# Attention stage of a two-layer model on one core: q and k split in high and low halves, two heads stacked on 128 rows, scores begun per half of a batch, first pass over three banks

## What was changed

The q and k projections are split in a high and a low fp32r half (ScalarE writes the high one with the bias, VectorE the rest), stored, and stacked as three slots of 16 rows per head and one slot of 16 bias rows, so that a head takes 64 rows and two heads 128. The product of the halves is scaled by 0.25 in the exponential. Projections, stores and loads are made per quarter (half of the features of one batch), and scores begin when the first quarter is stacked. The loads of the stack and of the maxima are issued by GpSimd. The first pass fills banks 5, 6 and 7 in turn; a fill of the first two query blocks holds two heads and is reduced in one instruction, so a group of four heads has 12 fills instead of 16. The turned maxima and the turned-back outputs take their turn in the same ring. The maxima are sent as two fp32 halves. The copy of the output moves from VectorE to ScalarE, the sum of x and the output bias to GpSimd; and the expert weights of slots 0 to 4 are loaded between the maxima of groups 3 to 7.

The diff, cut to its core:

```diff
+        with ExitStack() as only_a:
+            made = sets(only_a, [
+                ("PROJ_high", 0, [B * QT, S]), ("PROJ_low", 4096, [B * QT, S]),
+                ("QS", 21504, [H // 2, T]), ("KS", 29696, [H // 2, T]), ("MAX_HL", 42496, [2, 2 * P])])
+        PROJ_HL = [made[f"PROJ_{n}"] for n in HL]
+        QK_STACK = [made["QS"], made["KS"]]
+        MAX_HL = made["MAX_HL"][0:4 * QT, :, :].rearrange("p i (q n) -> p i q n", q=2)
...
-        QK6 = [cut(21504 + 8192 * w, 8192, BF16) for w in range(2)]
+        STACK_ROWS = [[t[s:P:4, :, :] for s in range(4)] for t in QK_STACK]
...
+        SLOT_PARTS = [[0, 0, 1], [0, 1, 0]]
+        BIAS_SLOT = 3
+        MAX_ROW = 4 * 4 + BIAS_SLOT
+        PROJ = [(c, j, w) for c in range(B) for j in range(2) for w in range(2)]
+        PROJ_BANK = [0, 1, 2, 3, 1, 2, 3, 4]
+        V_BANK = [4, 0, 0, 1]
+
+
+        FILLS = [(0, (0, 2)), (0, (1, 3)), (1, (0, 2)), (1, (1, 3)), (2, (0,)), (2, (1,)), (2, (2,)),
+                 (2, (3,)), (3, (0,)), (3, (1,)), (3, (2,)), (3, (3,))]
+        N_FILLS = len(FILLS)
+        FIRST_FILLS = 2 * N_FILLS + 3
+        UNITS_A = [(G, j) for G in range(GROUPS) for j in range(QT)]
+        STEP_FILLS = 3
...
+        def ring_bank(use):
+            return 5 + RING_AT[use] % 3
...
+            def store_parts(n):
+
+                c, j, w = PROJ[n]
+                wait(sp, sem(f"parts_stored{w}"), 32 * (n // 2))
+                for x, done in ((0, "a_proj_high"), (1, "a_proj_low")):
+                    sp.wait_ge(sem(done), n + 1)
+                    sp.dma_start(scratch[w, x, j * P:(j + 1) * P, c * S:(c + 1) * S], PROJ_HL[x][:, n, :].bitcast(F32))                        .then_inc(sem(f"parts_stored{w}"), 16)
+
+            def store_maxima(k):
+                sp.wait_ge(sem("a_taken"), TAKEN["maxima", k])
+                for a in range(2):
+                    sp.dma_start(max_rows[k, a].rearrange("q x n -> x q n"),
+                                 MAX_HL[8 * a:8 * a + 8, k % 2].bitcast(F32)).then_inc(sem(f"maxima_stored{k % 2}"), 16)
...
+            for n in range(7):
+                store_parts(n)
+            store_maxima(0)
+            store_parts(7)
+            sp.dma_start(W_A[3], io["L0_attn_wo"].rearrange("(k p) n -> p k n", p=P)).then_inc(sem("w_o0"), 16)
+            sp.dma_start(X[:, :, :], io["x"].rearrange("(t p) n -> p t n", p=P)).then_inc(sem("x_in"), 16)
+            sp.dma_start(biasrow[:, 1, :], io["L0_attn_bo"].rearrange("(o n) -> o n", o=1).to_broadcast([P, D]))                .then_inc(sem("x_in"), 16)
+            store_maxima(1)
+            store_maxima(2)
+            for w in range(2):
+                sp.wait_ge(sem(f"parts_stored{w}"), 128)
+            for k in range(3, GROUPS):
+                load_experts((k - 3,))
+                store_maxima(k)
             sp.dma_start(rw0[:, :, :], io["router_w0"].rearrange("(k p) e -> p k e", p=P)).then_inc(sem("route_in"), 16)
             sp.dma_start(rc[:, :], io["route_consts"]).then_inc(sem("route_in"), 16)
-            for slot_n in range(E0 + 1):
-                gu, dn = W_B(slot_n)
-                if slot_n == 5:
-                    sp.wait_ge(sem("a_values"), 32)
-                if slot_n == 6:
-                    sp.wait_ge(sem("a_proj"), TT)
-                src_gu = io["L0_shared_gate_up"] if slot_n == 0 else io["L0_w_gate_up"][slot_n - 1]
-                src_dn = io["L0_shared_down"] if slot_n == 0 else io["L0_w_down"][slot_n - 1]
-                name = "w_shared0" if slot_n == 0 else "w_routed0"
-                sp.dma_start(gu, src_gu.rearrange("(k p) n -> p k n", p=P)).then_inc(sem(name), 16)
-                sp.dma_start(dn, src_dn.rearrange("(j p) n -> p j n", p=P)).then_inc(sem(name), 16)
+            load_experts(range(5, E0 + 1))
...
+            def load_bias_rows(c):
+                for w in range(2):
+                    pool.dma_start(STACK_ROWS[w][BIAS_SLOT][:, :, c * S:(c + 1) * S], io["a_bias"][w].bitcast(F32R))\
+                        .then_inc(sem(f"bias_rows_in{c}"), 16)
+
+            def stack(quarter):
+
+                c, j = quarter // 2, quarter % 2
+                for w in range(2):
+                    pool.wait_ge(sem(f"parts_stored{w}"), 32 * (quarter + 1))
+                    for s in range(3):
+                        pool.dma_start(STACK_ROWS[w][s][:, 4 * j:4 * j + 4, c * S:(c + 1) * S],
+                                       scratch[w, SLOT_PARTS[w][s], j * P:(j + 1) * P, c * S:(c + 1) * S]
+                                       .rearrange("(p x) t -> x p t", x=32).bitcast(F32R))\
+                            .then_inc(sem(f"stacked{quarter}"), 16)
+
+            def load_maxima(k):
+                b, g = k // 4, k % 4
+                pool.wait_ge(sem(f"maxima_stored{k % 2}"), 32 * (k // 2 + 1))
+                pool.dma_start(QK_STACK[0][MAX_ROW:P:32, 2 * g:2 * g + 2, b * S:(b + 1) * S],
+                               max_rows[k].rearrange("a q (p i) n -> (a q) p (i n)", p=2).bitcast(F32R))\
+                    .then_inc(sem(f"max_rows_in{k % 2}"), 16)
+
+            load_bias_rows(0)
...
+            stack(0)
+            stack(1)
+            load_bias_rows(1)
+            load_maxima(0)
+            stack(2)
+            stack(3)
+            load_maxima(1)
+            load_maxima(2)
+            pool.wait_ge(sem("x_in"), 32)
+            nc.gpsimd.tensor_tensor(X[:, :, :], X[:, :, :], biasrow[:, 1, :].unsqueeze(1).to_broadcast([P, TT, D]),
+                                    ALU.add).then_inc(sem("x_plus_bo"), 1)
+            for k in range(3, GROUPS):
+                load_maxima(k)
...
+            def ring_free(use):
+
+                r = RING_AT[use]
+                if r >= 3:
+                    pe.wait_ge(sem("a_taken"), TAKEN[RING[r - 3]])
+
+            def stacked(w, b, h, lo, hi):
+
+                return QK_STACK[w][64 * (h % 2):64 * (h % 2) + 64, h // 2, b * S + lo:b * S + hi]
+
+            def fill(k):
+
+                b, g, i, heads = heads_of(k)
+                w, bank, n = (i + 1) * P, ring_bank(("fill", k)), len(heads)
+                if k % N_FILLS == 0:
+                    pe.wait_ge(sem(f"stacked{2 * b + g // 2}"), 96)
+                    pe.wait_ge(sem(f"bias_rows_in{b}"), 32)
+                ring_free(("fill", k))
+
+                def scores(at):
+                    h = 4 * g + heads[at]
+                    nc.tensor.matmul(PS[:, bank, at * w:(at + 1) * w], stacked(0, b, h, i * P, w), stacked(1, b, h, 0, w),
+                                     start=at == 0, stop=False, skip_group_check=True)
+
+                scores(0)
+                if n == 2:
+                    scores(1)
+                by_head = PS[:, bank, 0:n * w].rearrange("p (h k) -> p h k", h=n)
+                ins = nc.tensor.matmul(by_head[:, :, i * P:w], identb[:, :],
+                                       maskb[:, :].unsqueeze(1).to_broadcast([P, n, P]), start=False, stop=True,
+                                       skip_group_check=True)
+                ins.then_inc(sem("a_filled"), 1)
+                if k % N_FILLS == N_FILLS - 1:
+                    turn_maxima(k // N_FILLS)
...
+            for n in range(4):
+                project(n)
+            project_v(0)
+            project_v(1)
             pe.wait_ge(sem("consts_in"), 64)
-            pe.wait_ge(sem("bias_rows_in"), 64)
-            pe.wait_ge(sem("stacked0"), 192)
+            for k in range(FIRST_FILLS):
+                fill(k)
+                if k in (2, 5, 8, 11):
+                    project(4 + k // 3)
+                if k in (14, 17):
+                    project_v(k // 3 - 2)
+            pe.wait_ge(sem("a_proj_low"), 8)
             pe.wait_ge(sem("v_copied"), 4)
-            pe.wait_ge(sem("q32_ready"), 8)
-
-            ahead = [(b, h, i) for b in range(B) for h in range(H) for i in range(QT)]
-
-            def first_pass(n):
-                for _ in range(min(n, len(ahead))):
-                    if ahead[0] == (1, 0, 0):
-                        pe.wait_ge(sem("stacked1"), 192)
-                    scores(*ahead.pop(0))
-
-            first_pass(4 * QT + 2)
-            turn_maxima(0)
-            first_pass(4 * QT)
-            turn_maxima(1)
-            first_pass(2)
-            units = [(b, g, j) for b in range(B) for g in range(4) for j in range(QT)]
-            pe.wait_ge(sem("max_rows_in0"), 16)
+            k = FIRST_FILLS
             for x in range(2):
-                scores_t(*units[0], x)
-            for u, (b, g, j) in enumerate(units):
-                G = 4 * b + g
-                if j == QT - 1 and G + 1 < GROUPS:
-                    pe.wait_ge(sem(f"max_rows_in{(G + 1) % 2}"), 16 * ((G + 1) // 2 + 1))
-                for x in range(2):
-                    if u + 1 < len(units):
-                        scores_t(*units[u + 1], x)
-                    first_pass(1)
-                if j == QT - 1 and G + 2 < GROUPS:
-                    turn_maxima(G + 2)
```

(200 more changed lines are left out.)

156 lines of the change are left out of this document (51 added, 105 removed).

## The computation

```python
q = heads(x @ wq + bq)
k = heads(x @ wk + bk)
v = heads(x @ wv + bv)
scores = einsum('bhqd,bhkd->bhqk', q, k) / sqrt(16)
bias = slopes[:, None, None] * (pos[None, :] - pos[:, None])
causal = where(pos[None, :] > pos[:, None], -inf, 0.0)
attn = softmax(scores + bias + causal, axis=-1)
out = einsum('bhqk,bhkd->bhqd', attn, v)
out = out.transpose(0, 2, 1, 3).reshape(B, S, D) @ wo + bo
x = layernorm(x + out)      # then the MoE feed-forward, a gated linear
                            # attention, and a second block with attention and MoE
```

## Baseline

| what | before |
|---|---|
| time, median of 3 (lowest, highest) | 1125.62 us (1125.31, 1127.38) |
| profiled execution: its own time, its span | 1125.8 us, 1124.0 us |
| busy: TensorE, VectorE, ScalarE, GpSimd | 975.1, 640.7, 402.9, 291.6 us |
| mean granted clock of TensorE | 0.933 |
| window 30 to 45 us: TensorE, VectorE busy; clock; DMA | 0.38, 5.13 us; 0.68; 115 GB/s |
| window 60 to 75 us: TensorE, VectorE busy; clock; DMA | 11.77, 11.46 us; 0.50; 120 GB/s |
| window 110 to 130 us: TensorE, VectorE busy; clock; DMA | 17.91, 15.29 us; 1.00; 4 GB/s |
| window 170 to 190 us: TensorE, VectorE busy; clock; DMA | 17.17, 7.05 us; 1.00; 381 GB/s |

### Its profile

The page is one execution under the profiler, slowest core; times in us unless marked ns, Lnnn a source line. Parts: engine busy times, 40 slices in busy tenths (PEclk is TensorE's granted clock), DMA queues, the critical chain, the costliest instruction groups (busy, mean ns, idle before and its releaser), DMA issues. The chain is left out here.

```text
span 1124.0 us, 15565 instructions
## 1 busy us (share of the span) xinstructions
PE 975.1 (87%) x5415; PEld 715.6 (64%) x5416; DVE 640.7 (57%) x1378; ACT 402.9 (36%) x850; POOL 291.6 (26%) x352
## 2 busy tenths in 40 slices
PE   7066987999992889868999999999999879999995
PEld 3023445666661345456888888888888668888884
DVE  5264764322224345777777777787777655444445
ACT  3003453222120432224555555545555332222222
POOL 1000000200005054532443434334340305343420
PEclk9657999799996799989999999999999899999998
DMA  9993009401113200001112111211101105434321
GB/s 258 116 153 86 4 4 370 172 24 35 41 37 119 75 1 1 28 2 38 38 40 75 39 39 38 70 44 39 38 11 38 57 3 154 128 99 131 100 71 37
DMA packets 44473, 80.05 MB, mean 71 GB/s; under 512 B 5280, under 2 KB 30096, under 8 KB 44400
## 3 DMA queue, kind: packets, MB, share of 16 engines
q1 hardware_dynamic: 40544, 73.03, 23.5%
q0 software_dynamic: 1264, 4.06, 1.0%
q10 hardware_dynamic: 2592, 2.00, 0.7%
HBM read 69.74 MB, written 9.34 MB: 70 GB/s over the span
## 5 line engine op out<-in xcount | busy, mean ns | idle before, releaser
L1552 POOL CAST WP_high<-A 128x256 fp32r<-128x256 f32 x128 | 52.9, 413 | 240.2 <-DVE rinv L1338 233.8
L1238 ACT ACTIVATE A<-PS,negmax 128x128 f32<-128x128 f32 (+3 forms) x128 | 67.7, 529 | 129.5 <-DVE negmax L1332 129.5
L1554 POOL TENSOR_TENSOR WP_low<-A,WP_high 128x256 fp32r<-128x256 f32 x128 | 98.8, 772 | 10.2
L1977 DVE TENSOR_REDUCE negmax<-PS 128x1 f32<-128x128 f32 (+3 forms) x128 | 59.0, 486 | 60.3 <-PE PS L1778 60.1
L1443 ACT ACTIVATE A<-PS 128x512 f32<-128x512 f32 x50 | 29.8, 598 | 143.3 <-PE PS L1483 143.3
L1483 PE MATMUL PS<-XT_high,W_high 128*128 128x512 f32 x200 | 79.1, 395 | 0.0
L1625 DVE TENSOR_TENSOR A<-PS,A 128x512 f32<-128x512 f32 x44 | 30.4, 692 | 85.2 <-PE PS L1483 80.8
L1483 PE MATMUL PS<-XT_low,W_high 128*128 128x512 f32 x200 | 78.6, 393 | 0.0
L1483 PE MATMUL PS<-XT_high,W_low 128*128 128x512 f32 x200 | 78.5, 393 | 0.0
L1341 DVE TENSOR_SCALAR A<-A,rinv 128x128 f32<-128x128 f32 (+3 forms) x128 | 74.8, 585 | 4.5
L1776 PE MATMUL PS<-A 128*128 128x128 bf16 (+3 forms) x128 | 42.5, 349 | 35.3 <-DMA A<-qk_parts 27.3
(11 more groups left out here) (279 smaller groups left out, 2604.7 us busy)
## 6 DMA issues: line engine op xcount, KB each, us to landing
A<-in_w_qkv SPq DMA_DIRECT2D x16, 768.0 KB, 4.4
A<-in_w_chunks SPq DMA_DIRECT2D x25, 384.0 KB, 3.3
A<-in_L_w_gate_up SPq DMA_DIRECT2D x8, 1024.0 KB, 13.3
A<-qk_parts SPq DMA_DIRECT2D x24, 256.0 KB, 14.8
A<-in_L_w_down SPq DMA_DIRECT2D x8, 512.0 KB, 12.2
A<-in_w_o SPq DMA_DIRECT2D x16, 256.0 KB, 2.6
A<-cw_rows SPq DMA_DIRECT2D x8, 512.0 KB, 4.0
qk_parts<-A SPq DMA_DIRECT2D x8, 384.0 KB, 10.9
```

Of the source, the lines that this page charges most:

```text
L1238: nc.scalar.activation(PB1[:, N % 4, 0:w], PS[:, N % 2, 0:w], ACT.Exp, bias=negmax[:, N % 8:N % 8 + 1], accum_out=rowsum[:, N % 8:N % 8 + ...
L1554: nc.gpsimd.tensor_tensor(WP[m % 2][1][:, half], raw, WP[m % 2][0][:, half].bitcast(F32), ALU.subtract)\
L1977: nc.vector.tensor_reduce(negmax0[:, b, bass.ds(QT * h + i, 1)], PS[:, 6 + i % 2, 0:(i + 1) * P], AX_X, ALU.max, negate=True).then_inc(sem ...
```

## Expected

It took the road of the q and k parts, then a ping-pong, to bound the kernel. An earlier loop start and a shorter loop gave 1125.6 - 34 - 7 = 1084.6 us; predicted 1084 us, range 1069 to 1101.

## Measured

The edit cost 3.8% of the run time.

| what | before | after |
|---|---|---|
| time, median (lowest, highest) | 1126.43 us (1125.31, 1127.38), 4 runs | 1169.51 us (1162.19, 1173.18), 4 runs |
| profiled execution: its own time, its span | 1125.8, 1124.0 us | 1169.19, 1167.1 us |
| first score | 57.70 us | 25.11 us |
| main loop: first transposed score, start of the first transpose behind the last turn back | 91.94, 178.95 us | 61.70, 220.82 us |
| busy in the loop: TensorE; granted clock | 78.45 of 86.96 us; 0.97 | 152.11 of 159.10 us; 0.60 |

The ratio is 1.038, interval [1.0356, 1.0403]: slower by 43 us.

A forecast was written before the change was run, and what follows sets the result against it.

The forecast's parts named there:

- the one for the loop: Attention main loop: fp32r costs no more than bf16, reductions shrink, engines stop alternating waits; 87 us become about 80, 7 less.
- The start: Before the main loop: fewer split operations and quarter loads; first score near 31 us, loop near 58 us, 34 us earlier.
- three quarters of the first batch's load: Ahead of the first score: this share of loading and the serial wait behind its stores go; first score 27 us earlier.
- the first fills: Between first score and main loop: 27 fills with the projections between them take about 26 us.
- The wait of 12.16 us for the maxima: TensorE ahead of the main loop: group 0's maxima travel during the first fills, so this wait goes.
- VectorE's share: Reductions in the attention stage: fall from 7.8 to 7.2 us a group of four heads.
- The way to lose that was named: GpSimd-queued slice loads amid expert weights make maxima late; six groups stall some 8 us each, 1130 us; slower: 0.03.
- the third bank: Attention loop: with it the two engines stop waiting for each other in turn; part of the 7 us less.

## Looking back

### Why the prediction was wrong

The forecast was 1084 us, 1069 to 1101 us, and 0.95 that the kernel gets faster; it took 1169.51 us against 1126.43 us.

- **The main cause.** The changed kernel feeds the score matmuls with fp32r operands of 64 rows in place of bf16 operands of 128. The loop of the attention stage grew from 87.0 to 159.1 us by it, while the granted clock of TensorE in the loop fell from 0.97 to 0.60. With nothing put back but the 128 rows (zeros in the added ones on the key side, which leaves out the odd heads' scores) the kernel took 1098.97 us, 70.5 us less; with nothing put back but bf16 it took 1103.60 and 1104.44 us, 65.5 us less, and 1123.33 and 1127.67 us in two executions at a lower clock; with both it took 1078.65 us, 90.9 us less. The two gains add up to more than both together give, which fits with each edit alone bringing most of the clock back (0.98 in the loop with 128 rows, 0.90 in the profiled execution with bf16).
- **The step that failed** is the one for the loop: "fp32r costs no more than bf16, since its 512-column matmuls start 0.23 us apart", and from it 87 us becoming about 80. The rows were read rightly, but they were of full-height matmuls of 512 columns in a row, with matmuls of one type before and behind. In the loop each fp32r score stands beside a bf16 mask matmul of 128 columns. There, with 128 rows at full clock, a fixed piece of the loop (two transposed scores of 128 columns with their masks, and a score tile of 512 columns with its mask) took 0.71 us in fp32r against 0.50 us in bf16. The fp32r load takes 201 to 209 ns against 100 to 102 ns, and the mask's load behind an fp32r score begins only 0.01 us ahead of its matmul, where behind a bf16 score it begins 0.05 to 0.21 us ahead. The Trainium skill bears on this: "TensorE: Matmul & The Clock Gate", section "Weight-path perf modes — Fast Weight Load (FWL) and DoubleRow", has the compiler's fast weight load on for 128 weights of a type other than FP32; the loads of this case, twice as long in fp32r, agree with it if fp32r counts as FP32 there.
- **Left out altogether** was the height; the forecast has no term for it. Half the rows cost 0.36 us of that same piece at full clock (1.07 against 0.71 us in fp32r, 0.86 against 0.50 us in bf16). In bf16 the traces show how: where 64-row scores and 128-row masks alternate, each weight load begins 0.01 us or less ahead of its matmul, and 0.05 to 0.21 us ahead where both have 128 rows. Ahead of the loads of the masks behind the first pass's scores the idle time was 18.4 us with 64 rows and 0.3 us with 128. The same page of the Trainium skill, section "Step-by-step: what each phase is for", has weight loads pulled ahead of matmuls under way if their row groups don't conflict or the load goes to the background buffer; the trace of the bf16 kernel with 128 rows agrees (up to 0.21 us ahead), and that with 64 rows in bf16 shows no such pull from a score to its mask or back.
- **Left out as well** was the clock. The forecast has no term for it, and its paces are those of full clock. In the kernel before, the loop had 0.97. The changed kernel had 0.50 to 0.76 in the windows of its loop, with TensorE busy 18.4 to 19.9 of 20 us, and at 0.50 the piece of work took 1.67 us instead of 1.07 us. A busy TensorE was no warrant for the clock. What drives the clock down is open beyond this: either of the two edits raises it.
- **The start was nearly right, in part by luck.** The quarters and the shorter splits were to bring the first score at 31 us and the loop at 58 us; they came at 25.11 and 61.70 us against 57.70 and 91.94 us before. Two misses of opposite sign lie in that. The first score came 6 us too early for the forecast. Its working had three quarters of the first batch's load go, but it is half (6 loads of 256 KB ahead of the first score instead of 12); on the other hand a load landed in 6.0 to 8.2 us instead of 14.8 us. Then the first fills, the score tiles written ahead of the loop, took 36.6 us instead of about 26, part of them at a clock of 0.50. The wait of 12.16 us for the maxima ahead of the loop went as said.
- **VectorE's share was right**, and did not set the time: the reductions fell to 7.1 us a group of four heads (21.6 + 17.4 + 11.1 + 6.8 = 56.9 us over eight groups) against 7.2 forecast, on an engine that in the loop was busy 48.5 of 159.1 us.
- **The way to lose that was named**, late maxima behind GpSimd's queue and the expert weights, didn't occur: no wait of TensorE for the maxima's load is in the trace of after.

That the order of the work, the smaller loads and the third bank don't cause the loss is shown by the kernel with both operands put back: its 1078.65 us lie in the range that was forecast. It is no version to use, as it leaves out the odd heads' scores and half the bytes of the key loads. The kernel with bf16 halves of q and k on 64 rows computes all heads; its short executions, 1103.60 and 1104.44 us, lie below the 1126.09 us that the kernel before took beside it, its long ones, 1123.33 and 1127.67 us, don't clearly.

### What to carry to other kernels

When a matmul changes type or height, read its cost from rows with the same neighbours: a pace of back-to-back wide full-height matmuls of one type says little of short ones between matmuls of another type or height. Here two heads of 64 rows took the place of one of 128, and where 64-row and 128-row matmuls alternated the loads lost their overlap (0.36 us in a piece of 0.86 to 1.07 us), and the clock fell as well. And in every trace check the granted clock in the windows of the stage before believing that a busy TensorE is a fast one.

### What the runs showed of the hardware that had not been expected

- TensorE at 96% busy (152.11 of 159.10 us) with a mean granted clock of 0.60, in half-height fp32r matmuls; the same stream at full height, with zeros in the added rows of one operand, ran at 0.98.
- The cost of the half height at full clock was the same in both types, 0.36 us in a piece of three score matmuls and three masks. In bf16 it lay in weight loads that began 0.01 us or less ahead of their matmul, both from a 64-row score to a 128-row mask and back, instead of 0.05 to 0.21 us ahead.
- Over 128 rows in both, a bf16 mask's load behind an fp32r score began 0.01 us ahead of its matmul, behind a bf16 score 0.05 to 0.21 us ahead.
- A fp32r weight load of 128 columns took 201 to 209 ns, a bf16 one 100 to 102 ns, at nearly full clock.
- The bf16 kernel with 64 rows took 1103.60, 1104.44, 1123.33 and 1127.67 us on the same chip, at a mean granted clock of 0.948, 0.944, 0.927 and 0.918. Only the first has a trace, so where in the kernel the clock was lost in the others is open.
- 96 added full-height matmuls, by estimate 18 us in sum, moved the time of the changed kernel by 1.2 us, while the mean clock over the span was 0.921 in four of five executions, against 0.895 to 0.904 without them.
